# Attention 3: y copied between two groups of exponentials, transposed k ahead of the small norms, v ahead of an inverse

### Which function is being tuned?

```python
def _L3_xattn_ref(emb, context, Wq, Wk, Wv, Wu, bu, qn_w, qn_b, kn_w, kn_b):
    # emb, context: (16, 128, 128); 16 heads of 64
    q = (emb @ Wq.T).reshape(B, SQ, N_HEADS, KQ_DIM).transpose(0, 2, 1, 3)
    k = (context @ Wk.T).reshape(B, SK, N_HEADS, KQ_DIM).transpose(0, 2, 1, 3)
    v = (context @ Wv.T).reshape(B, SK, N_HEADS, KQ_DIM).transpose(0, 2, 1, 3)
    q = _layernorm(q, qn_w, qn_b)
    k = _layernorm(k, kn_w, kn_b)
    attn = jnp.einsum('bhqd,bhkd->bhqk', q, k) * scale
    attn = jax.nn.softmax(attn, axis=-1)
    out = jnp.einsum('bhqk,bhkd->bhqd', attn, v)
    out = out.transpose(0, 2, 1, 3).reshape(B, SQ, N_HEADS * KQ_DIM)
    return out @ Wu.T + bu
x = x + _L3_xattn_ref(_layernorm(x, axis=-1), ctx_1024, ...)
```

### What was edited?

In ScalarE's list the copy of y moves from behind the fourth group of exponentials to between the third and the fourth, and the two copies of the transposed k (with their scale and bias) move ahead of the copy of the output `oT` and of the two small norm operations (`rstd`, `head_rstd`). In VectorE's list the first copy of v moves ahead of the inverse of the first sums. No instruction is added or taken away, and nothing changes in size.

```diff
@@ attn3_act, body @@
         if s.exists():
             exp(s, 2)
-            exp(s, 3)
         if pr.exists():
             keep_y(pr)
+        if s.exists():
+            exp(s, 3)
         if n3.exists():
             nc.scalar.copy(K.xT[:, n3.par, :], taken("xT")[:, 0:T]).then_inc(K.a_done, 1)
         if nx.exists():
             keep_qkT(nx, 0)
+        if nx.exists():
+            keep_qkT(nx, 1)
         if s.exists():
             keep_oT(s, 0)
         if st.exists():
             rstd(st)
         if n2.exists():
             head_rstd(n2, 0)
-        if nx.exists():
-            keep_qkT(nx, 1)
         if n2.exists():
             keep_qk(n2, 1)
@@ attn3_dve, body @@
             row_max(s, 0)
             row_max(s, 1)
+        if nx.exists():
+            keep_v(nx, 0)
+        if s.exists():
             invert(s, 0)
         if nx.exists():
-            keep_v(nx, 0)
             keep_v(nx, 1)
         if s.exists():
             invert(s, 1)
```

### What does the profiler show before the change?

One profiled execution on the slowest core, in us unless ns is written; L12 is line 12 of the kernel. 1 busy time (PEld: TensorE's weight loads), 2 busy tenths in 40 slices (PEclk: granted clock), 3 DMA queues, 4 the chain that ended last, 5 costly groups with the idle time before them and its releaser, 6 DMA issues. The chain is left out here.

```text
span 1328.4 us, 31283 instructions
## 1 busy us (share of the span) xinstructions
PE 1017.7 (77%) x9662; PEld 751.5 (57%) x9662; DVE 786.8 (59%) x2776; ACT 657.6 (50%) x1915; POOL 578.8 (44%) x823
## 2 busy tenths in 40 slices
PE   2638999699889788836749998368488888889756
PEld 2414555488778466536726665357155666556545
DVE  5846777455555588642338775425376676666443
ACT  2734665332332478612326665123267777777543
POOL 3735777400000677335476663254544444445300
PEclk9967999799999699957959999579689999999989
DMA  3090000400000000001350000012100000000000
GB/s 104 24 362 1 1 0 5 152 1 1 0 1 1 11 11 8 2 20 55 114 210 10 8 6 2 17 56 58 38 9 9 7 5 8 8 8 4 1 9 24
DMA packets 37069, 45.53 MB, mean 34 GB/s; under 512 B 4976, under 2 KB 31344, under 8 KB 35952
## 3 DMA queue, kind: packets, MB, share of 16 engines
q1 hardware_dynamic: 28608, 23.89, 5.5%
q10 hardware_dynamic: 6320, 16.30, 3.3%
q0 software_dynamic: 2048, 4.20, 1.0%
HBM read 29.36 MB, written 15.01 MB: 33 GB/s over the span
## 5 line engine op out<-in xcount | busy, mean ns | idle before, releaser
L382 ACT ACTIVATE shared<-bank 128x512 f32<-128x512 f32 x192 | 104.2, 595 | 50.3 <-PE bank L260 47.0
L614 POOL CAST ks<-pcol 128x16 bf16 (+1 forms) x32 | 8.8, 274 | 248.1 <-DVE qkv L495 185.1
L1611 ACT ACTIVATE shared<-bank,m 128x128 f32<-128x128 f32 x256 | 90.1, 378 | 46.3 <-DVE m L1676 46.3
L1776 POOL TENSOR_TENSOR shared<-shared,rec 128x512 f32<-128x512 f32 x64 | 79.2, 1246 | 65.6 <-DVE rec L1681 65.6
L516 DVE TENSOR_REDUCE m<-bank 128x4 f32<-128x512 f32 x128 | 82.3, 684 | 42.9 <-PE bank L230 42.6
L1770 POOL TENSOR_TENSOR early<-early 128x1024 f32<-128x1024 f32 x32 | 60.6, 1893 | 99.3 <-ACT early L1588 99.3
L981 ACT ACTIVATE grouped<-bank 128x512 f32<-128x512 f32 x76 | 44.8, 598 | 100.8 <-PE bank L911 100.8
L606 POOL TENSOR_TENSOR ks<-qkv,one 128x384 bf16<-128x384 f32 x96 | 69.8, 727 | 49.3 <-PE bank L204 32.5
L1067 DVE TENSOR_TENSOR shared<-grouped,bank 128x512 f32<-128x512 f32 x76 | 51.8, 687 | 51.3 <-PE bank L911 36.6
L510 DVE CUSTOM_DVE_ANT_0 shared<-bank,amf 128x128 bf16<-128x128 f32 x256 | 56.7, 286 | 41.1 <-issue 41.0
L909 PE MATMUL bank<-xh,w_lo 128*128 128x512 f32 x152 | 66.8, 439 | 16.0 <-DVE xl L1028 8.5
(11 more groups left out here) (310 smaller groups left out, 2946.7 us busy)
## 6 DMA issues: line engine op xcount, KB each, us to landing
rows_in<-w SPq DMA_DIRECT2D x4, 2048.0 KB, 14.7
ctx<-in_ctxT SPq DMA_DIRECT2D x64, 64.0 KB, 1.8
early<-in_w ACTq DMA_DIRECT2D x2, 2048.0 KB
w<-in_w ACTq DMA_DIRECT2D x2, 2048.0 KB
early<-in_w ACTq DMA_DIRECT2D x3, 1024.0 KB, 17.2
early<-rows_in SPq DMA_DIRECT2D x46, 64.0 KB, 1.8
rows_in<-shared SPq DMA_DIRECT2D x46, 64.0 KB, 1.6
w3qkv<-in_w3qkv ACTq DMA_DIRECT2D x1, 1536.0 KB
```

What stands on the lines that cost most here:

```text
L382: nc.scalar.activation(K.pt[:, u % 2, :], K.pC[u % 2][:, :], ACT.Exp).then_inc(K.exp_done, 1)
L1611: op = nc.scalar.activation(K.pt[:, u % 2, a * T:(a + 1) * T], K.pS[u % 2][:, a * T:(a + 1) * T], ACT.Exp, bias=K.m[:, h:h + 1], accum_out ...
L1776: nc.gpsimd.tensor_tensor(p, p, K.rec[:, 4 * u:4 * u + 4].unsqueeze(2).to_broadcast([T, 4, T]), ALU.mult).then_inc(K.p3_ready.sem, 1)
```

### How fast was the old version?

| | before |
|---|---|
| time, median of 3 runs | 1335.08 us (1330.89 to 1337.37) |
| the profiled execution's own time | 1330.23 us |
| its span | 1328.4 us |
| TensorE matmul busy | 1017.7 us, 77% |
| VectorE busy | 786.8 us, 59% |
| ScalarE busy | 657.6 us, 50% |
| GpSimd busy | 578.8 us, 44% |
| exponentials of attention 3 (L1611), first to last start | 971.0 to 1254.8 us |
| TensorE busy within 1140 to 1160 us | 17.74 of 20 us, granted clock 1.00 |

### Did it help?

Run time went up by 2.8%.

| | before | after |
|---|---|---|
| time, median of 4 runs | 1333.80 us (1330.89 to 1337.37) | 1370.05 us (1367.94 to 1376.24) |
| ratio to before | 1 | 1.0278, 95% interval 1.0254 to 1.0302 |
| the profiled execution's own time | 1330.23 us | 1370.34 us |
| its span | 1328.4 us | 1368.5 us |
| exponentials of attention 3, first to last start | 971.0 to 1254.8 us | 971.2 to 1291.6 us |

A forecast was written before the change was run, and what follows sets the result against it. In attention 3 it took TensorE as busiest but not the whole limit, idle about two microseconds a step on uncopied banks. k and y gain nothing, v 0.5 us over sixteen steps, 8 us: 1327 us, between 1316 and 1335.

The forecast's parts named there:

- Which waits the change attacks: Attention 3, TensorE per step: 0.39 us for v, 0.93 us for transposed k, 0.62 us for y; the change aims at all three.
- The head norm 1.9 us later: VectorE, attention 3: head norm waits for small norms now behind the k copies, starting near 1134.4 in place of 1132.49.
- the slack of 1.86 us: VectorE's idle time between the head norm's group and the next row maxima, predicted to be used up by the later start.
- the row maxima come when they came before: VectorE, attention 3: with the slack just used up, the next row maxima keep their time; the k part gains about nothing.
- The move of y brings nothing: Attention 3: q transposes could go earlier but are held behind the third and fourth probabilities; fourth exponentials end later; no gain.
- v is worth 0.3 to 0.6 us a step: v's copy fills VectorE's wait for exponentials; q projection starts 0.39 us sooner; 0.5 us over sixteen steps, 8 us.
- The way to the other side, 1342 us: Head norm 0.5 us beyond the slack holds row maxima each step, late inverse delays GpSimd's scaling; about 1342 us; slower: 0.06.

### Why was the prediction wrong, and in which steps?

The kernel took 1370.05 us where it took 1333.80 us before, 36 us more; the prediction was 1327 us, between 1316 and 1335, with a chance of 0.06 for slower.

**The main cause.** ScalarE's copies of the transposed k now stand ahead of the small norm operations, so VectorE's head norm starts late, and the addition of y behind it starts while GpSimd squares k. It then ends just behind the squaring (0.15 us in the step above): 1.98 us in place of 0.28, in 11 of the 16 steps (in two more the second addition takes 1.87 us in place of 0.29), directly ahead of the row maxima for which ScalarE's exponentials and, through v, TensorE wait. With the k order as the only change the kernel took 1366.37 us. With all of the change but the k order it took 1325.26 us. With the change whole and only GpSimd's squaring of k made to wait for the addition it took 1345.07 us, and with the addition put ahead of the late head norm 1328.36 us.

**The sum of one step.** Between the change without its k order (17.7 us a step) and the change (20.8 us) lie 3.1 us: 1.7 us for the held addition (what that one wait took out of the step's second stretch, 13.25 against 11.56 us in the mean), 0.6 us for the held normalising of x (1.2 us in every second step; gone when the squaring of q waits too), and 0.8 us for the late head norm with the additions of ordinary length behind it (11.57 against 10.75 us with no meeting left; with the additions ahead of the head norm, as late as it is, 10.75 us). Against the kernel before, the y and v moves give back 0.8 us of that, which leaves the 2.3 us a step of the steady loop. The first of the sixteen steps lost more, 4.1 us (21.87 against 17.81), and some of the last ones less.

**Which waits the change attacks: right for k, only in name for y.** TensorE waited for copies of v, k and y. In 180 us the wait for k fell from 8.4 to 3.5 us. That for y fell from 6.2 to 2.0 us, but the same transposes of q then waited 5.7 us for the copy of x's transpose, which had stayed behind the fourth exponentials.

**The head norm 1.9 us later, the slack of 1.86 us used up, "the row maxima come when they came before": the step that failed.** The lateness was placed about rightly: counted from the third row maxima the head norm started at 7.52 us before and at 9.61 us after, 2.1 us later. But the work behind it, additions of 0.29 us each, was moved with its old durations into a time in which GpSimd is busy. The trace of the kernel before, in the step that the prediction read, has both:

```profile
1133.64 0.29 DVE L1709 TENSOR_TENSOR y<-yb,rows 128x128 f32<-128x128 f32 x1
1134.08 0.29 DVE L1710 TENSOR_TENSOR x<-x,y 128x128 f32 x1 [0.15 <-DVE y L1709]
...
1135.80 1.89 POOL L1770 TENSOR_TENSOR early<-early 128x1024 f32<-128x1024 f32 x1 [5.29 <-ACT early L1588]
```

The additions had ended 1.4 us before the squaring started. Moved by the prediction's 1.9 us, the first would start at 1135.54 and the second at 1135.98, inside the squaring; and the k projection that the prediction put some 0.7 us earlier moves the squaring towards them. In the run it came 0.3 us earlier (10.55 against 10.83 us after the third row maxima), and the first addition started 0.2 us behind its start. What such a meeting costs stood in the same trace, at the start of attention 3, where a head norm of 1.22 us takes 2.63 us beside a squaring:

```profile
959.01 1.89 POOL L1770 TENSOR_TENSOR early<-early 128x1024 f32<-128x1024 f32 x1 [4.04 <-ACT early L1588]
959.35 2.63 DVE L1701 TENSOR_TENSOR early<-early,rh 128x1024 f32<-128x1024 f32 x1 [0.49 <-ACT rh L1596]
```

Even with no meeting left the step did not hold in full: with GpSimd's squarings of k and q both made to wait for VectorE the kernel took 1335.86 us, and a steady step was 0.8 us longer than with the k order put back (18.5 against 17.7 us). The y and v moves alone bring the head norm 0.5 us forward, to 7.01 us after the third row maxima, so the k order moved it by 2.6 us against a slack of 1.87 us.

**The move of y brings nothing: wrong, on the other side.** The y and v moves without the k order shorten the second stretch of a step from 11.26 to 10.75 us. That stretch holds no copy of v, so the 0.51 us is put down to y, by reasoning; no run moved y alone. With them ScalarE no longer waits 0.58 us ahead of the copies of the transposed q, and all that follows in its list comes sooner. That the whole of these two moves came to 8 us, as predicted for v alone, is luck.

**v is worth 0.3 to 0.6 us a step: about right in size, taken back by a second meeting.** The first stretch of a step fell from 7.28 to 6.97 us with v and y moved, 0.3 us. In the whole change GpSimd squares q sooner, at 1143.16 in one step, and VectorE's normalising of x at 1143.22 took 1.92 us in place of 0.34. This happened in every second step of the loop. With the k order put back the squaring of q starts half a microsecond behind the normalising, and nothing is held.

**The way to the other side, 1342 us:** it had the late head norm exceeding the slack by 0.5 us, and the late inverse delaying GpSimd's scaling. The first was right in kind and came to 0.8 us; the second did not show, as the kernel got faster with the inverse late and the k order put back. The operations held by GpSimd, 1.7 and 0.6 us a step, cost nearly three times as much as the lateness, and the prediction named no such thing.

**What got longer beside the squaring of k, and what did not.** The addition, which has two inputs in SBUF, took 1.98 us; with the squaring cut in halves it took 1.13 us and the second addition 0.89 us. The copy of v and the row maxima, both out of PSUM, took 0.69 us and 1.28 us for two beside the same squaring (at 1113.08 and 1111.66 in the run in which the squaring of k waits). Why the ones got longer and the others did not, no run shows.

### What carries over to other kernels?

When an operation is moved in time, look at what the neighbouring engine does at the new time, not only at the length of the slack: here an addition of 0.28 us pushed 2.1 us later landed on a GpSimd operation and took 1.98 us, directly ahead of the row maxima for which ScalarE waited 50.0 of 180 us. In an engine's list, put short work that is ready ahead of a late wait, not behind it; moving the addition ahead of the late head norm took 42 us off the changed kernel. Changes bundled into one should be timed apart: two of these three moves were worth 8 us (1333.26 to 1325.26 us beside each other), and the third cost 33 us alone and 45 us on top of the other two.

### What did the runs show of the hardware that was not expected?

- The time by which VectorE's instructions got longer beside GpSimd's squaring is counted as busy, not as idle: VectorE's busy time rose from 786.8 to 815.8 us with the same 2776 instructions. The additions of y went from 4.9 to 23.6 us in all, those to x behind them from 4.7 to 7.8 us and the normalisings from 5.4 to 13.3 us, sixteen instructions each. In the durations of one line the difference is easy to see: the additions of y took 281 to 1983 ns after, with a median of 1980, and 280 to 654 ns before, with a median of 284.
- Not all of VectorE's instructions got longer. Beside the squaring the addition of y, with two inputs in SBUF, took 1.98 us in place of 0.28, and the normalising, which reads 128x128 f32 from SBUF, 1.92 us in place of 0.34. The copy of v and the row maxima, out of PSUM, took 0.69 us and 1.28 us for two there. The sums over squared heads, one SBUF input of 128x1024 f32 and a reduction, took 1.19 to 1.22 us in the kernel before, 29 of the 32 beside GpSimd's scaling; the first three, which met no GpSimd operation, took 1.21 to 1.22 us.
- GpSimd's instructions got longer too, where VectorE's head norm had started first: the squaring took 2.04 us in place of 1.89 (1114.55 in the run with y added ahead of the head norm), and the first of two scalings 1.93 us in place of 1.04 (1109.04 in the kernel before).
